# A graph and expert layer on one core: its final stage as one pipeline in fours

## The chip, the cores and the metric

The kernel runs on one core of one Trainium2 chip. A core has TensorE (PE, matmuls), VectorE (DVE), ScalarE (ACT), GpSimd (POOL), SyncE (SP, which here only issues transfers) and 16 DMA engines. The metric is device time in microseconds (us), the median of several executions. The kernel before takes 1803.41 us (three runs, 1802.33 to 1803.88).

## The reference, cut to what matters

6250 nodes of 256 channels pass a graph attention and a mixing block, and then a mixture of 16 experts, two of them per node, whose output is normalised and added:

```python
x = x + gnn(xn, edges, ...) + mix(xn, ...)
# ffn, on h = layernorm(x):
topk_vals, topk_idx = top_k(h @ gate_w + gate_b, 2)
topk_w = softmax(topk_vals)
moe = sum(topk_w[..., None] * sel, axis=2)     # sel: the outputs of the two chosen experts
y = h + moe
mu = mean(y, axis=-1); var = var(y, axis=-1)
x = x + (y - mu) / sqrt(var + 1e-5) * gamma + beta
```

The change concerns the lines from `moe` on. Everything ahead of them is the same in both kernels.

## The kernel before, in words

Nodes stand in 49 tiles (`TILES`) of 128 rows, the last with 106. The stage ahead of the final one runs the experts' matmuls and scatters each row's two expert outputs to `moe_d` in DRAM; it ends with a barrier of all engines. By then `work` holds h for every tile, and `acc` holds x with beta already added.

The final stage works in 7 groups (`GROUPS`) of 7 tiles (`G`). Per tile:

- SyncE loads the two expert outputs (128 x 512 f32, 256 KB) of a whole group into one of two buffers of `y_got` (`region` in the profile, L1988 and L1993). From group 2 on, a load waits until the group two before has been summed. After that load SyncE issues the store of a group two before (L2000), which waits for that group's last result. SyncE does all this in the order of the code.
- ScalarE writes two diagonal matrices of the tile's two shares (L2040, `share_diag`, four tiles deep).
- TensorE adds up h + share0 * y0 + share1 * y1 in PSUM: the identity times h (L2025), and two diagonals times the expert outputs (L2028). Two tiles share a bank. A group has four of the eight banks, so a group waits for the group two before to leave its banks (`stretched`).
- VectorE takes the statistics of the sum (`bn_stats`, L2061). For a whole group it then forms mean and variance with seven small operations (`layer_stats`, L228 to L235), each waiting for the one before. ScalarE takes the root (L2051) and VectorE the reciprocal (L2069). `final` makes (sum - mean) * gamma from PSUM for 7 tiles (L2073, which frees the banks), and then multiplies by the reciprocal root and adds `acc` for 7 tiles (L2077).

VectorE's order sets the stage: `spread_of(g)` with the seven small operations, `final(g - 1)`, `invert(g)`. So the banks of group g - 1 come free only after all sums of group g are there. GpSimd has nothing to do in this stage.

Of the kernel before, what the change touches and what calls it, by code (L numbers as in the profile page):

```python
# [7 lines left out]
P = 128  # L8
# [138 lines left out]
def build(nc, x, src, dst, gnn_W, a_src, a_dst, Wqkv, Wout, bout, gate_w, gate_b, w1, b1, w2, b2,  # L147
          gamma, beta, out):
    ctx = ExitStack()
    with ctx:  # L150
# [1134 lines left out]
        with ExitStack() as stage2:  # L1285
# [664 lines left out]
            with ExitStack() as stage:  # L1950
                def tmp(name, shape, dt=F32):
                    return stage.enter_context(nc.sbuf_tensor(name, shape, dt))

                stats = tmp("stats3", [P, TILES, 6])
                mean, rstd, small = (tmp(n, [P, TILES]) for n in ("mean3", "rstd3", "small3"))
                DIAGS = 4
                diag = tmp("share_diag", [P, DIAGS, 2, P])
                y_got = big[:, 0:2 * G * 2 * C].rearrange("p (b i q c) -> p b i q c", b=2, i=G, q=2)
                FIRST = (0, 1, 3, G)
                y_first = [sem(f"y_first{k}") for k in range(len(FIRST) - 1)]  # L1960
                y_in = [sem(f"y_in{b}") for b in range(2)]
                cb_dve = sem("cb_dve")
                var3_ready, sqrt3 = sem("var3_ready"), sem("sqrt3")
# [5 lines left out]
                LAST_STORES = ((0, 4), (4, 6))  # L1969

                PAIRS = -(-G // 2)

                def sum_of(t):
                    g, i = t // G, t % G
                    return bank[g % 2 * PAIRS + i // 2][:, (i % 2) * C:(i % 2 + 1) * C]

                def pair_end(t):
                    return t // G * G + min(t % G | 1, G - 1) + 1

                with nc.Block() as block:  # L1980
                    @block.sync
                    def _(sp):
                        def load(g):

                            full = G - 1 if g == GROUPS - 1 else G
                            if g == 0:
                                for k, (a, z) in enumerate(zip(FIRST, FIRST[1:])):
                                    sp.dma_start(y_got[:, 0, a:z, :, :].rearrange("p i q c -> p i (q c)"),  # L1988
                                                 moe_t[a:z, :, :, :].rearrange("t p q c -> p t (q c)")).then_inc(y_first[k], 16)
                                return  # L1990
                            if g > 1:
                                sp.wait_ge(summed, (g - 1) * G)
                            sp.dma_start(y_got[:, g % 2, 0:full, :, :].rearrange("p i q c -> p i (q c)"),  # L1993
                                         moe_t[g * G:g * G + full, :, :, :].rearrange("t p q c -> p t (q c)")).then_inc(y_in[g % 2], 16)
                            if full < G:
                                sp.dma_start(y_got[0:LAST, g % 2, full, :, :], moe_t[TILES - 1, 0:LAST, :, :]).then_inc(y_in[g % 2], 16)
# [111 lines left out]
```

## Time and profile before

| | us |
|---|---|
| median of three runs | 1803.41 |
| the profiled execution | 1805.25 |
| its span, first to last instruction | 1803.7 |
| final stage in the span, first load to the end | 1685.1 to 1803.7 |
| TensorE's first matmul and last sum of the stage | 1687.8 and 1784.7 |
| mean granted clock of TensorE over the span | 0.927 |

The page of the profile gives busy times as shares of the whole span, of which this stage is 6.6%. What the change can do is therefore read from views that are cut to the stage. In the timeline a row is one or several equal instructions in a run: its start, its length from the first's start to the last's end, and in square brackets the idle time ahead of it with what ended it. An engine's instructions overlap a little, so that the distance between two starts, not the length of one, is an instruction's price. An f32 matmul is two instructions. "DMA" lines have the share of the 16 DMA engines that is busy.

### The profile page before, as it was taken

The page shows a single profiled execution, that of the slowest core. Times are in us where ns is not written, and L with a number is a line of the kernel's source. Part 1 is how long each engine was busy: PE and PEld are TensorE (multiplying, and loading weights), DVE is VectorE, ACT ScalarE, POOL GpSimd, SP SyncE. Part 2 cuts the span into 40 slices and gives each one's busy share as a digit, 9 for nine tenths or more (in the row PEclk, how much of TensorE's full clock was granted, in tenths as well). Part 3 has the DMA queues.
Part 4 walks back from the last instruction along what each step waited for, and adds up shares of the span by engine and source line. Part 5 has one row for each costly group of instructions (what it writes and reads, how often), then busy time and mean ns, then how long its engine had stood idle before and what let it go on. Part 6 is the DMA issues. An engine that isn't in the chain of part 4 may idle for free. (4 is left out here: it accounts for less than half of the span.)

```text
span 1803.7 us, 34146 instructions
## 1 busy us (share of the span) xinstructions
PE 1501.3 (83%) x9917; PEld 1214.1 (67%) x9917; DVE 827.6 (46%) x2062; ACT 596.6 (33%) x1628; POOL 985.6 (55%) x979
## 2 busy tenths in 40 slices
PE   2896988888885999999999777543999999999774
PEld 2663545444454888877877666432999999999653
DVE  5685444434446565555554287650222222222265
ACT  1693222222222333323332055650333333333331
POOL 4365777777777777777777335452333333332000
PEclk8798999999998999999999887755999999999887
DMA  9666666666665545555555545436746678674353
GB/s 311 218 217 184 176 175 175 171 174 177 172 169 147 137 133 135 134 136 135 141 138 139 149 140 152 158 93 177 255 161 211 205 253 263 222 244 153 123 184 121
DMA packets 179791, 313.67 MB, mean 174 GB/s; under 512 B 24038, under 2 KB 119657, under 8 KB 179328
## 3 DMA queue, kind: packets, MB, share of 16 engines
q0 software_dynamic: 51872, 162.28, 32.3%
q1 hardware_dynamic: 125472, 148.21, 25.9%
q10 hardware_dynamic: 2400, 2.62, 0.5%
q8 instruction: 21, 0.34, 0.1%
q14 instruction: 26, 0.21, 0.0%
HBM read 315.57 MB, written 60.78 MB: 209 GB/s over the span
## 5 line engine op out<-in xcount | busy, mean ns | idle before, releaser
L735 POOL DMA_INDIRECT got<-table,idx x627 | 673.4, 1074 | 208.1 <-issue 145.7
L841 PE MATMUL bank<-got,onehot 128*128 128x264 bf16 x1881 | 293.0, 279 | 67.7 <-DMA got<-table,idx 66.0
L890 PE MATMUL bank<-region,kvz 128*128 128x264 bf16 x2352 | 306.4, 276 | 0.0
L841 PEld LDWEIGHTS bank<-got,onehot 128*128 128x128 bf16 x1881 | 172.8, 98 | 153.8 <-DMA got<-table,idx 97.3
L1926 POOL DMA_INDIRECT moe_d<-region,goal x114 | 111.9, 982 | 292.3 <-DVE region L1906 288.9
L890 PEld LDWEIGHTS bank<-region,kvz 128*128 128x128 bf16 x2352 | 226.9, 98 | 28.5
L1881 ACT ACTIVATE region<-bank,b1T 128x128 f32<-128x128 f32 x456 | 130.4, 368 | 337.9 <-PE bank L1837 337.9
L768 ACT CAST kvz<-bank 128x392 bf16<-128x392 f32 x256 | 124.5, 486 | 282.8 <-PE bank L879 282.0
L1906 DVE TENSOR_TENSOR region<-bank,b_bc 128x256 f32<-128x256 f32 x114 | 48.4, 425 | 329.0 <-PE bank L1847 329.0
L850 PE MATMUL bank<-kvz,region 128*128 128x512 f32 x392 | 183.5, 613 | 6.7 <-DVEq L966 6.4
L1556 POOL DMA_INDIRECT slots_x<-region,slot x98 | 97.5, 995 | 111.6 <-ACT region L1508 67.9
L1022 DVE TENSOR_TENSOR region<-iota_h,low_cols 128x512 bf16<-128x512 bf16 x128 | 89.3, 698 | 145.7 <-PE bank L879 144.8
L999 DVE TENSOR_REDUCE kv_var<-kvz 128x16 f32<-128x1024 f32 x49 | 59.8, 1220 | 188.9 <-ACT kvz L758 188.9
L850 PEld LDWEIGHTS bank<-kvz,region 128*128 128x128 f32 x392 | 73.3, 197 | 85.7 <-issue 77.1
L1023 DVE TENSOR_TENSOR region<-iota_k,key_cols 128x784 bf16<-128x784 bf16 x128 | 123.9, 968 | 0.0
L1837 PEld LDWEIGHTS bank<-region 128*128 128x128 f32 x928 | 115.0, 195 | 7.7 <-issue 4.8
L1837 PE MATMUL bank<-region 128*128 128x128 f32 x928 | 115.7, 279 | 4.2 <-DMA region<-in_L_ffn_w 4.2
L994 DVE TENSOR_TENSOR onehot<-iota_h,dst_cols 128x1280 bf16<-128x1280 bf16 x66 | 93.9, 1424 | 45.2 <-PE bank L841 45.2
L1837 PEld LDWEIGHTS bank<-region,kvz 128*128 128x128 f32 x896 | 108.8, 192 | 2.9
L1847 PE MATMUL bank<-region 128*128 128x256 f32 x464 | 109.6, 379 | 0.0
L1837 PE MATMUL bank<-region,kvz 128*128 128x128 f32 x896 | 109.1, 275 | 0.0
L1847 PE MATMUL bank<-kvz,region 128*128 128x256 f32 x448 | 106.0, 379 | 0.0
(292 smaller groups left out, 2077.5 us busy)
## 6 DMA issues: line engine op xcount, KB each, us to landing
region<-in_L_ffn_w SPq DMA_DIRECT2D x116, 512.0 KB
kvz<-in_L_ffn_w SPq DMA_DIRECT2D x112, 512.0 KB
region<-slots_x SPq DMA_DIRECT2D x114, 128.5 KB, 3.6
region<-xnT_d SPq DMA_DIRECT2D x98, 128.0 KB, 2.4
got<-table,idx POOLq DMA_INDIRECT x627, 3.3
region<-moe_d SPq DMA_DIRECT2D x5, 1792.0 KB, 9.9
table<-region SPq DMA_DIRECT2D x6, 1386.0 KB, 5.7
xnT_d<-xnT SPq DMA_DIRECT2D x49, 128.0 KB, 2.6
```

The source lines that it names most:

```text
L735: pool.indirect_dma_start(got[:, i, :, :].rearrange("p q c -> p (q c)"), None, table, bass.IndirectOffsetOnAxis(ap=idx[:, u, i:i + 1], axis=0)
L768: act.copy(pair_counts[u][:, :, 2 * QUAD * s:2 * QUAD * (s + 1)], bank[2 + s % 2][:, 0:2 * KEYS].rearrange("p (t n) -> p t n", t=TILES)).t ...
L841: m = pe.matmul(bank[u][:, 0:ROW], onehot[:, i, :], got[:, i, q, :], start=i == 0 and q == 0, stop=i == SLICES - 1 and q == PARTS - 1)
L850: m = pe.matmul(to[:, :], kv_x[:, b, c * P:(c + 1) * P], wkvT[:, c, o:o + INNER], start=c == 0, stop=c == 1)
L890: m = pe.matmul(bank[4 + u][:, 0:ROW], pair_counts[u][:, t, :], parts[:, t, q, :], start=t == 0 and q == 0, stop=t == TILES - 1 and q == P ...
L994: dve.tensor_tensor(onehot[:, a:z, :], over(iota_h[:, :], z - a), spread(dst_cols[:, bass.ds(j * SLICES + a, z - a)], P), ALU.is_equal).th ...
L1023: dve.tensor_tensor(key_hot[:, m % 2, :, :], over(iota_k[:, :], 4), spread(key_cols[:, at], KEYS), ALU.is_equal).then_inc(hot_ready, 1)
L1556: pool.indirect_dma_start(slots_x, bass.IndirectOffsetOnAxis(ap=slot[:, q, i:i + 1], axis=0), stage_x[:, i, q, :], None, bounds_check=SLOT ...
L1837: m = pe.matmul(bank[2 + b][:, f * P:(f + 1) * P], w1_s[i][:, c, f * P:(f + 1) * P], inT[:, b, c * P:(c + 1) * P], start=c == 0, stop=c == 1)
L1847: m = pe.matmul(bank[4 + b][:, 0:C], hid[:, b, f, :], w2_s[i][:, f, :], start=f == 0, stop=f == FC - 1)
L1881: a = act.activation(hid[:, b, f, :], bank[2 + b][:, f * P:(f + 1) * P], ACT.Relu, bias=b1T[:, bass.ds(e * FC + f, 1)])
L1926: pool.indirect_dma_start(moe_d, bass.IndirectOffsetOnAxis(ap=goal[:, m, :], axis=0), res[:, m % 4, :], None, bounds_check=2 * TILES * P - ...
```

## The change

The groups of seven go. Loads of two tiles (512 KB) run round a ring of 16 tiles with eight semaphores; a load waits until the two tiles sixteen before it are summed. Sums of two tiles each go round all eight banks, and TensorE waits, for each second tile from tile 16 on, until the two tiles sixteen before have been read. VectorE works in fours: four `bn_stats`, four `bn_aggr` (mean and variance of a tile in one instruction, in place of the seven small operations), then at once the four (sum - mean) * gamma of the same four, and then the four last operations of the four before. The reciprocal root comes from GpSimd: eps is added, and the sum raised to the power -0.5 in a second instruction. ScalarE only makes diagonals. Stores go out in fours (512 KB); SyncE puts the first behind load 13 (of 25), and one more behind each second load after it.

```diff
-                y_got = big[:, 0:2 * G * 2 * C].rearrange("p (b i q c) -> p b i q c", b=2, i=G, q=2)
+                RING, DIAGS, FOUR = 16, 4, 4
+                y_got = big[:, 0:RING * 2 * C].rearrange("p (i q c) -> p i q c", i=RING, q=2)
+                y_in = [sem(f"y_in{c}") for c in range(RING // 2)]
-                    return bank[g % 2 * PAIRS + i // 2][:, (i % 2) * C:(i % 2 + 1) * C]
+                    return bank[t // 2 % 8][:, (t % 2) * C:(t % 2 + 1) * C]
+                        def load(c):
+                            a, z = 2 * c, pair_end(2 * c)
+                            if c >= RING // 2:
+                                sp.wait_ge(summed, a - RING + 2)
...
+                        for c in range(PAIRS):
+                            load(c)
+                            if c >= RING // 2 + 5 and c % 2 == 1:
+                                store(*fours[stored])
+                                stored += 1
+                        for a, z in fours[stored:]:
+                            store(a, z)
 # tensor, in add_up(t):
-                            if g > 1:
-                                pe.wait_ge(stretched, pair_end(t - 2 * G))
+                            if t % 2 == 0:
+                                c = t // 2
+                                pe.wait_ge(y_in[c % (RING // 2)], 16 * (c // (RING // 2)) + 16)
+                                if t >= 16:
+                                    pe.wait_ge(stretched, t - 14)
 # scalar:
-                            group_rstd = rstd[:, g * G:(g + 1) * G]
-                            act.wait_ge(var3_ready, g + 1)
-                            act.activation(group_rstd, group_rstd, ACT.Sqrt).then_inc(sqrt3, 1)
+                    @block.gpsimd
+                    def _(pool):
+                        steps = Steps(pool, cb_pool)
+                        steps.done(pool.memset(halves[:, :], -0.5))
+                        for b, (a, z) in enumerate(fours):
+                            pool.wait_ge(var3_ready, b + 1)
+                            steps.done(pool.tensor_scalar(rstd[:, a:z], mv[:, a:z, 1], EPS, None, ALU.add))
+                            pool.tensor_tensor(rstd[:, a:z], rstd[:, a:z], halves[:, 0:z - a], ALU.pow).then_inc(rstd_ready, 1)
 # vector:
-                            layer_stats(dve, steps, stats, mean, rstd, small, at)
+                            for t in range(a, z):
+                                steps.go(dve.bn_aggr(mv[:, t, :], stats[:, t, :]))
+                            dve.wait_ge(cb_dve, steps.n)
                             dve.sem_inc(var3_ready, 1)
-                        def invert(g):
-                            group_rstd = rstd[:, g * G:(g + 1) * G]
-                            dve.wait_ge(sqrt3, g + 1)
-                            steps.done(dve.reciprocal(group_rstd, group_rstd))
-                        for g in range(1, GROUPS):
-                            spread_of(g)
-                            final(g - 1)
-                            invert(g)
-                        final(GROUPS - 1)
+                        for b, (a, z) in enumerate(fours):
+                            spread_of(a, z)
+                            stretch(a, z)
+                            if b > 0:
+                                final(b - 1)
+                        final(len(fours) - 1)
```

What VectorE has in a row before, from the second group's statistics on (`stats`, `mean`, `rstd`, `small` are the small per-tile numbers, `bank` is PSUM, `region` holds `work`):

```order
L2061 BN_STATS stats<-bank 128x6 x7
L228 TENSOR_TENSOR mean<-stats 128x7
L229 TENSOR_TENSOR small<-mean 128x7
L230 TENSOR_TENSOR rstd<-stats 128x7
L232 TENSOR_SCALAR rstd<-rstd 128x7
L233 SCALAR_TENSOR_TENSOR rstd<-small,rstd 128x7
L234 TENSOR_TENSOR mean<-stats 128x7
L235 TENSOR_SCALAR mean<-mean 128x7
L2073 SCALAR_TENSOR_TENSOR region<-bank,mean,gamma_bc 128x256 x7
L2077 SCALAR_TENSOR_TENSOR region<-region,rstd,acc 128x256 x7
L2069 RECIPROCAL rstd<-rstd 128x7
```

And what it has now, from the start of the stage (`mv` is mean and variance):

```order
L2054 BN_STATS stats<-bank 128x6 x4
L2057 BN_AGGR mv<-stats 128x2 x4
L2063 SCALAR_TENSOR_TENSOR region<-bank,mv,gamma_bc 128x256 x4
L2054 BN_STATS stats<-bank 128x6 x4
L2057 BN_AGGR mv<-stats 128x2 x4
L2063 SCALAR_TENSOR_TENSOR region<-bank,mv,gamma_bc 128x256 x4
L2071 SCALAR_TENSOR_TENSOR region<-region,rstd,acc 128x256 x4
```

The reads of PSUM now follow their own statistics, where they stood behind those of the next group; the operation that needs the reciprocal root stays one unit behind.

SyncE's transfers before, from the second group's load on (`moe_d` to `region` is a load, `region` to `out` a store):

```order
L1993 DMA region<-moe_d 128x7x512 x2
L2000 DMA out<-region 128x7x256
L1993 DMA region<-moe_d 128x7x512
L2000 DMA out<-region 128x7x256
L1993 DMA region<-moe_d 128x7x512
```

And now, from the first load on:

```order
L1989 DMA region<-moe_d 128x2x512 x14
L1997 DMA out<-region 128x4x256
L1989 DMA region<-moe_d 128x2x512 x2
L1997 DMA out<-region 128x4x256
L1989 DMA region<-moe_d 128x2x512 x2
L1997 DMA out<-region 128x4x256
```

Fourteen loads now stand ahead of the first store, and two between stores, where one large load stood.

## Rows read from the trace of the kernel before

**Rows 1.** The page: the span and the chain that ended last, by engine.

```profile
span 1803.7 us, 34146 instructions
...
PE 3%; DVE 1%; DMA 1%; issue 0%; SPq 0%; DVEq 0%
```

**Rows 2.** The chain in order of time, final stage: start us, us, what.

```profile
1685.08 2.64 DMA region<-moe_d
...
1760.21 12.72 DMA region<-moe_d
```

**Rows 3.** Waits from 1676 us on: us in total, times, longest us.

```profile
DVE stats L2061 <- PE bank L2028: 49.1, 25, 14.5
...
PE bank L2025 <- DMA region<-moe_d: 20.8, 3, 9.8
...
PE bank L2025 <- DVE region L2073: 10.3, 3, 4.1
```

**Rows 4.** Stretches of 2 us: busy time by engine, granted clock, DMA share, GB/s.

```profile
1688.00:1690.00 2.00, 2.00 (x5) 1.61 (x6) 0.00 (x0) 0.00 (x0) 0.00 (x0) 0.50 1.04 279
...
1694.00:1696.00 2.00, 2.00 (x11) 1.77 (x10) 0.38 (x2) 1.07 (x4) 0.00 (x0) 1.00 1.05 404
...
1708.00:1710.00 2.00, 0.53 (x3) 0.13 (x1) 1.30 (x7) 0.69 (x2) 0.00 (x0) 1.00 0.00 0
...
1718.00:1720.00 2.00, 2.00 (x11) 1.77 (x10) 0.33 (x1) 1.02 (x4) 0.00 (x0) 1.00 0.98 256
...
1724.00:1726.00 2.00, 0.00 (x0) 0.00 (x0) 2.00 (x6) 0.00 (x0) 0.00 (x0) 0.50 0.80 306
```

**Rows 5.** TensorE, timeline of the stage: start us, us, engine, line, operation.

```profile
1687.77 1.22 PE L2025 MATMUL bank<-region,ident 128*128 128x256 f32 x2 [9.80 <-DMA region<-moe_d]
...
1692.83 0.59 PE L2025 MATMUL bank<-region,ident 128*128 128x256 f32 x2
...
1701.89 0.59 PE L2025 MATMUL bank<-region,ident 128*128 128x256 f32 x2
```

**Rows 6.** VectorE, timeline: four ready statistics, and the end of the stage.

```profile
1716.35 1.50 DVE L2061 BATCH_NORM_STATS2 stats<-bank 128x6 f32<-128x256 f32 x4
...
1784.77 0.43 DVE L2061 BATCH_NORM_STATS2 stats<-bank 128x6 f32<-128x256 f32 x1 [0.53 <-PE bank L2028]
...
1786.47 0.17 DVE L235 TENSOR_SCALAR mean<-mean 128x7 f32<-128x7 f32 x1
1786.80 2.83 DVE L2073 SCALAR_TENSOR_TENSOR region<-bank,mean,gamma_bc 128x256 f32<-128x256 f32 x7 [0.15 <-DVE mean L235]
1789.54 2.85 DVE L2077 SCALAR_TENSOR_TENSOR region<-region,rstd,acc 128x256 f32<-128x256 f32 x7
1792.31 0.20 DVE L2069 RECIPROCAL rstd<-rstd 128x7 f32<-128x7 f32 x1
...
1795.29 2.85 DVE L2077 SCALAR_TENSOR_TENSOR region<-region,rstd,acc 128x256 f32<-128x256 f32 x7
```

**Rows 7.** VectorE in the first stage: last statistic of a group, aggregation.

```profile
36.91 0.42 DVE L577 BATCH_NORM_STATS2 stats<-acc 128x6 f32<-128x256 f32 x1
37.37 0.58 DVE L582 BATCH_NORM_AGGREGATE spread<-stats 128x2 f32<-128x6 f32 x7
```

**Rows 8.** GpSimd and VectorE in the first stage, timeline.

```profile
15.11 1.52 POOL L387 TENSOR_TENSOR root<-reach,halves 1x7 f32<-1x7 f32 x1 [7.84 <-DVE reach L572]
16.63 0.54 POOL L388 TENSOR_TENSOR root<-reach,halves 1x1 f32<-1x1 f32 x1
...
21.86 3.98 DVE L610 TENSOR_TENSOR region<-endsf,node_q 128x3584 f32<-128x3584 f32 x1
...
22.16 3.83 POOL L397 CAST below_h<-region 128x128 bf16<-128x128 f32 x1
```

**Rows 9.** DMA issues from 1676 us on: KB each, median us to landing.

```profile
region<-moe_d SPq DMA_DIRECT2D x1, 512.0 KB, 3.8
```

**Rows 10.** SyncE, the issues of the last store.

```profile
1798.19 0.62 SPq L2011 DMA_DIRECT2D out<-region  x1
```

## What the change was forecast to do

> **What bounds the kernel now.** I read the page's chain first. It holds only TensorE, VectorE and DMA, all of it from the final stage [rows 1]: the chain followed back from the end reaches that stage's first load, issued at 1685.08 [rows 2], and the change touches nothing ahead of it. So the question is what fills the 118.6 us from there to 1803.7. The waits of the stage come next: TensorE stands still 20.8 us in three waits for loads (one of them, 9.8 us, lies ahead of the first matmul) and 10.3 us in three waits for L2073, which frees the banks; VectorE waits 49.1 us for sums [rows 3]. No engine is full, they take turns. The longest piece of the chain is a load issued at 1760.21 that takes 12.72 us [rows 2], because it had to wait for a whole buffer of seven. The stretches of 2 us show what a pause costs TensorE beyond itself: its granted clock is 1.00 while it works, still 1.00 in the pause at 1708, and 0.50 by 1724, in the pause for a load [rows 4]. After that it restarts at the lower of the two levels (1.2 instead of 2.4 GHz).
>
> **TensorE after the change.** It still does 49 tiles of the same six instructions. Pace at full clock: from 1692.83 to 1701.89 it takes seven tiles, 1.294 us each [rows 5]. The first two take 5.06 us (1687.77 to 1692.83) at granted clock 0.50 [rows 4, 5]; these stay, since the stage still begins with an idle TensorE. The first load is now 512 KB instead of 256: 262 KB more at the 404 GB/s of a stretch with loads alone [rows 4] is 0.7 us. First matmul: 1687.77 + 0.7 = 1688.4. Last sum, if nothing stops it: 1688.4 + 5.06 + 47 x 1.294 = 1754.3, where it was 1784.7 [rows 6]. These 30.4 us are what it gains: 21.3 us of pauses (31.1 less the 9.8 at the start), 9.8 us of restarts at the low clock (1687.8 to 1784.7 is 96.9, less 21.3, less the 65.8 that remain), less the 0.7.
>
> Would something stop it? The banks: at tile t it needs tile t - 15 read; VectorE reads a four some 2.9 us behind its last sum, 2 to 3 tiles, so there are over ten tiles in hand. The diagonals: as before, four deep, and ScalarE loses seven roots; its table switch goes too, but lay beside TensorE's work. Both at zero. The loads: eight are in flight from the start (16 tiles). In the steady state SyncE issues load c when tile 2c - 15 is summed, 14 tiles or 18 us ahead of its use, where the 512 KB load landed 3.8 us after its issue [rows 9]. SyncE now issues 38 transfers instead of 15; its longest single issue in my rows is 0.62 us [rows 10], so 24 us at most over some 75. What is queued behind its waits: load 14 stands behind the store of the first four, which waits for their results. These come at about sum 8 plus 4.5 us, 1705.8; load 14 may go at sum 14, 1709.0, anyway, and is needed at 1727.1. That wait hides.
>
> DMA amount: 12.8 MB in, 6.4 MB out. A four is 1.05 + 0.52 MB, and in its 5.27 us (below) that asks for 298 GB/s. Loads alone ran at 404 GB/s, a load with a store beside it at 256 in its slowest full stretch and 306 in a later one [rows 4]. Even 256 GB/s for all 19.25 MB ends 75 us after the first byte (about 1686.2, an estimate: 262 KB at 404 GB/s and a tail ahead of the landing at 1687.7 [rows 2]), at 1761.4, which is before VectorE is done. I take no cost, bounds 0 and +3 us.
>
> The Trainium skill speaks against the smaller transfers (DMA: Bandwidth & Descriptors, section Bandwidth, measured there for transfers that GpSimd issues): they should be batched to 1 MiB or more to reach three quarters of the peak. By it 512 KB pieces would stay under 0.75 x 404 = 303 GB/s, just what is asked for; with the lead of 14 tiles the sum would hardly change. No run here shows single 512 KB transfers in a steady stream.
>
> **VectorE after the change.** Per four: four `bn_stats` when the sums are there: 1.50 us is the length of four, 0.43 of one, so a start every 0.36 [rows 6]; the last takes 0.46 to the next start [rows 7]: 1.54. Four `bn_aggr`: 4/7 of 0.58 [rows 7] is 0.33, and 0.20 for the two waits and the semaphore (L235's start to L2073's is 0.33 for an instruction of 0.17 [rows 6]): 0.53. Four L2063: 2.74 / 7 = 0.391 each, 1789.54 - 1786.80 [rows 6]: 1.56. Four L2071: 2.77 / 7 = 0.396, 1792.31 - 1789.54 [rows 6]: 1.58 and 0.03 for the wait. With 0.03 more for the next wait: 5.27 us a four. TensorE needs 4 x 1.294 = 5.18. They are all but equal, and VectorE is the slower by 0.09: the stage becomes a pipeline with VectorE as its pace.
>
> Walk: sum 12 is there at 1688.4 + 5.06 + 10 x 1.294 = 1706.4; behind it the pair's statistics (0.82), 0.53, 1.56 and 1.61 make 4.52, so 1711.0. Nine more fours at 5.27: 1758.4. (At TensorE's pace it would be 1757.6.) Then tile 48 alone: 0.46 + 0.32 + 0.39, the last operations of the four before 1.61, its own 0.51: 1761.7. Last result so far: 1795.29 + 2.85 = 1798.1 [rows 6]. From it to the end of the span 5.6 us pass (store issued at 1798.19 [rows 10], end at 1803.7 [rows 1]). That store is the same 106 rows, with a store of four tiles just ahead of it as now: 5.6 stays. Span 1767.3, less 36.4.
>
> **GpSimd's root.** A power of seven elements takes 1.52 us, of one 0.54 [rows 8]: 0.16 per element, so 1.03 for four. Adding eps is not in the trace for four elements; it is bounded by nothing and by the 3.83 us that a cast took [rows 8], and I take 0.54, the nearest row in size. With 0.2 for the handovers 1.8 us. Who waits: `final(b)`, which has the reads of b, `final(b-1)` and the whole front part of the next four ahead of it, 1.56 + 1.61 + 1.54 + 0.53 + 1.56 = 6.8 us of cover. Even with the cast's 3.83 in place of the 0.54 the chain is 5.1 us and fits. Only the last tile has less: 0.39 + 1.61 = 2.0 us of cover against 0.54 + 0.54 + 0.2 = 1.3. The cast of 128 columns ended with VectorE's L610 (22.16 + 3.83 = 25.99 against 21.86 + 3.98 = 25.84 [rows 8]), an operation with two SBUF inputs: GpSimd seems to be held while VectorE runs such a one, and L2071 is one. If the last power is held until `final(11)` is done, it costs 0 to 1.2 us at the end; I take 0, since the cover stands on measured lengths and the holding on one pair of rows, and keep the 1.2 for the range. The Trainium skill (GPSIMD Engine Reference, section Key points) says that GpSimd shares its SBUF interfaces with VectorE and contends with instructions that have two SBUF inputs; the trace's pair of rows agrees with it, 3.83 us for 128 columns. By it VectorE might be the one held; but L610's 3.98 us for 3584 columns is 1.11 ns a column, against 1.55 for the 0.396 us and 256 columns of L2077, so I see no loss on VectorE's side.
>
> **Sum.** 30.4 us from TensorE's pauses and restarts, and the tail behind the last sum shrinks from 13.4 (1784.7 to 1798.1) to 7.4 (1754.3 to 1761.7), 6.0. Together 36.4 off the profiled execution's 1805.25, i.e. 1768.9. Its time lies 1.84 above the median; against the median of 1803.41 the forecast is 1767.0.
>
> **Rivals.**
> A, VectorE slower than its starts say. In the new order each kind of operation comes in fours with waits between; if starts did not overlap at all, a four would cost 4 x (0.43 + 0.48 + 0.47) + 0.6 + 0.1 = 6.2 us, 0.95 more, over ten fours +9.5: 1776.5. Against it: the same operations overlapped behind satisfied waits in rows 6.
> B, the transfers set the pace. In pieces of 512 KB with two directions mixed, at half of the best rate (202 GB/s) 19.25 MB take 95 us: 1781.5, and 2.5 us for the last store's end, less 0.3: 1784. For it: 298 asked against 256 measured in one stretch. Against it: the transfers behind that 256 were a load and a store started together after a pause.
> C, slower than before: TensorE's clock. If the new rhythm, which hops from bank to bank with short waits, kept the clock at its low level, a tile would cost 5.06 / 2 = 2.53 us throughout: 49 x 2.53 = 124, last sum 1812.4, end about 1825. It decides from 29 tiles at the low level on (36.4 / 1.24). For it: the clock does fall in this stage [rows 4]. Against it: it fell only in pauses of 5 us and more and held through the 3.1 us at 1708, and the new order has no such pause. The Trainium skill (TensorE: Matmul & The Clock Gate, section A second HAM failure mode) tells of a kernel whose cycling through PSUM banks idled TensorE briefly and often enough to make the clock oscillate. The trace speaks against it so far, with 1.00 through short waits.
> D, the ring does not do what it says: SyncE's waits for results hold back loads, and TensorE's 21.3 us of pauses stay: 1767 + 21.3 = 1788. Needs a load 18 us late.
>
> **Chances.** The forecast 0.82 (its own range 1764.5 to 1771), A 0.07, B 0.06, C 0.03, D 0.02. The range reaches down for a VectorE at TensorE's pace and quicker small steps (-1) and the start's 0.7, up over the root's 1.2, the DMA's 3 and to the edge of A: 1764.5 to 1776. Faster by over 0.2% (3.6 us, about what a measurement of this kernel can tell from no change) 0.96: all but C and a stray; within 0.2% 0.01; slower 0.03.
>
> **What would show it.** TensorE: no wait for a load after the first, granted clock 0.50 only in its first 5 us, 1.29 us a tile, last sum near 1754. VectorE: fours start every 5.2 to 5.3 us, hardly any wait for sums from the third four on, none for the root except at the last tile. DMA 250 to 300 GB/s throughout. Wrong would be: waits `bank <- DMA region` inside the stage (B, D), starts of L2063 or L2071 more than 0.40 apart (A), a clock of 0.50 beyond the first two tiles (C), or waits of L2071 for GpSimd in every four.

## The result, and the profile after

The changed kernel takes 1764.08 us, the median of four runs (1762.33 to 1764.94), against 1803.41; the ratio is 0.9782, 95% interval 0.9765 to 0.9798. It is 39.3 us faster. Forecast were 1767.0 us and a range of 1764.5 to 1776: the time lies 0.4 us under the lower bound, and the gain 2.9 us over the one forecast (36.4).

| | before | after |
|---|---|---|
| median | 1803.41 | 1764.08 |
| profiled execution, its span | 1805.25, 1803.7 | 1764.94, 1763.4 |
| first load of the final stage issued | 1685.08 | 1682.09 |
| final stage, from there to the end of the span | 118.6 | 81.3 |

So of the 40.3 us between the two spans 37.3 lie in the final stage and 3.0 ahead of it, where both kernels have the same instructions.

The page after, the span and the chain that ended last, which answers to [rows 1]:

```profile
span 1763.4 us, 34203 instructions
...
DVE 3%; PE 1%; issue 0%; DMA 0%; DVEq 0%
```

The waits from 1676 us on (us in total, times, longest us), which answer to [rows 3]:

```profile
POOL rstd L2044 <- DVEq L2059: 56.9, 13, 12.2
...
DVE stats L2054 <- PE bank L2022: 18.2, 3, 14.9
...
PE bank L2019 <- DMA region<-moe_d: 11.2, 1, 11.2
```

TensorE had three waits for loads and three for the banks. Now it has one, for the stage's first load, and none for a bank. VectorE waited 49.1 us for sums, now 18.2 in three waits, one of them the 14.9 ahead of its first instruction. GpSimd's waits are idleness between its small jobs.

TensorE at the start of the stage (timeline: start us, us), answering to [rows 5]:

```profile
1686.14 1.22 PE L2019 MATMUL bank<-region,ident 128*128 128x256 f32 x2 [11.16 <-DMA region<-moe_d]
...
1688.87 0.66 PE L2019 MATMUL bank<-region,ident 128*128 128x256 f32 x2
...
1690.22 0.59 PE L2019 MATMUL bank<-region,ident 128*128 128x256 f32 x2
```

VectorE's timeline, one four behind the other, and the end, answering to [rows 6]:

```profile
1698.19 0.76 DVE L2054 BATCH_NORM_STATS2 stats<-bank 128x6 f32<-128x256 f32 x2 [1.51 <-PE bank L2022]
...
1702.68 1.46 DVE L2054 BATCH_NORM_STATS2 stats<-bank 128x6 f32<-128x256 f32 x4
1704.17 0.38 DVE L2057 BATCH_NORM_AGGREGATE mv<-stats 128x2 f32<-128x6 f32 x4
1704.69 1.66 DVE L2063 SCALAR_TENSOR_TENSOR region<-bank,mv,gamma_bc 128x256 f32<-128x256 f32 x4
1706.27 1.67 DVE L2071 SCALAR_TENSOR_TENSOR region<-region,rstd,acc 128x256 f32<-128x256 f32 x4
1707.85 1.46 DVE L2054 BATCH_NORM_STATS2 stats<-bank 128x6 f32<-128x256 f32 x4
...
1754.47 0.43 DVE L2054 BATCH_NORM_STATS2 stats<-bank 128x6 f32<-128x256 f32 x1
...
1755.73 2.07 DVE L2071 SCALAR_TENSOR_TENSOR region<-region,rstd,acc 128x256 f32<-128x256 f32 x5
```

From 1702.68 to 1707.85 it does four statistics, four aggregations, four L2063 and four L2071 with no wait long enough to show as one, 5.18 us, and so on to the end (ten fours from 1702.68 to 1754.47, 51.8 us). The last operations of the twelfth four and of tile 48 are one row of five.

GpSimd's last two jobs, answering to [rows 8], and SyncE's first and last transfers, answering to [rows 2, 10]:

```profile
1751.32 0.23 POOL L2044 TENSOR_SCALAR rstd<-mv 128x4 f32<-128x4 f32 x1 [3.83 <-DVEq L2059]
1751.62 1.03 POOL L2045 TENSOR_TENSOR rstd<-rstd,halves 128x4 f32<-128x4 f32 x1
1755.26 0.23 POOL L2044 TENSOR_SCALAR rstd<-mv 128x1 f32<-128x1 f32 x1 [2.61 <-DVEq L2059]
1755.58 0.58 POOL L2045 TENSOR_TENSOR rstd<-rstd,halves 128x1 f32<-128x1 f32 x1
```

```profile
1682.09 21.63 SPq L1989 DMA_DIRECT2D region<-moe_d  x14
...
1757.85 0.36 SPq L1995 DMA_DIRECT2D out<-region  x1
```

Eps takes 0.23 us and the power of four 1.03. One stretch of the busy middle (length, busy time of TensorE, its weight loads, VectorE, ScalarE, GpSimd; granted clock, DMA share, GB/s), answering to [rows 4]:

```profile
1704.00:1732.00 28.00, 28.00 (x131) 24.64 (x131) 26.91 (x89) 14.74 (x44) 7.57 (x12) 1.00 0.89 290
```

### The profile page after: what moved, and what is told of

It is laid out like the page before. It is cut to its first block and busy times, and to the rows that moved or that the text cites. A ratio compares the mean times of both kernels' runs of the same rounds, so it can differ in the third digit from the quotient of the medians.

```text
span 1763.4 us, 34203 instructions
## 1 busy us (share of the span) xinstructions
PE 1489.2 (84%) x9917; PEld 1206.7 (68%) x9917; DVE 821.6 (47%) x2055; ACT 594.0 (34%) x1620; POOL 1002.7 (57%) x1006
## 5 line engine op out<-in xcount | busy, mean ns | idle before, releaser
L1556 POOL DMA_INDIRECT slots_x<-region,slot x98 | 97.8, 998 | 108.0 <-ACT region L1508 64.8
L1837 PEld LDWEIGHTS bank<-region 128*128 128x128 f32 x928 | 114.5, 195 | 7.4 <-issue 4.6
L1837 PE MATMUL bank<-region 128*128 128x128 f32 x928 | 115.1, 278 | 4.0 <-DMA region<-in_L_ffn_w 4.0
L1837 PEld LDWEIGHTS bank<-region,kvz 128*128 128x128 f32 x896 | 108.8, 192 | 2.9
L1837 PE MATMUL bank<-region,kvz 128*128 128x128 f32 x896 | 109.1, 275 | 0.0
```

Source lines behind the costliest of these rows:

```text
L1556: pool.indirect_dma_start(slots_x, bass.IndirectOffsetOnAxis(ap=slot[:, q, i:i + 1], axis=0), stage_x[:, i, q, :], None, bounds_check=SLOT ...
L1837: m = pe.matmul(bank[2 + b][:, f * P:(f + 1) * P], w1_s[i][:, c, f * P:(f + 1) * P], inT[:, b, c * P:(c + 1) * P], start=c == 0, stop=c == 1)
```

## The experiments

Since whole times differ by more than the effects asked for (see the first experiment), I compare mainly the stage's length within one profile: from the issue of its first load to the end of the span. That is one execution each. The kernels that ran twice repeat their stage within 0.2 us. The two slow tiles at its start differ by up to 1.2 us without any edit, though, so differences of about 1 us between stages are not safe by themselves.

| kernel | first load issued | end of span | stage |
|---|---|---|---|
| before | 1685.08 | 1803.7 | 118.6 |
| before, again | 1687.45 | 1806.2 | 118.8 |
| changed | 1682.09 | 1763.4 | 81.3 |
| changed, again | 1680.39 | 1761.8 | 81.4 |
| loads only | 1685.05 | 1798.2 | 113.2 |
| all but the loads | 1681.31 | 1766.5 | 85.2 |
| root on ScalarE | 1682.85 | 1768.7 | 85.9 |
| late reads of PSUM | 1680.21 | 1762.8 | 82.6 |
| identity left out | 1686.48 | 1764.0 | 77.5 |
| L2063 left out | 1678.13 | 1758.2 | 80.1 |
| both left out | 1686.79 | 1747.0 | 60.2 |
| first load in two | 1684.22 | 1765.1 | 80.9 |
| and warmed | 1683.26 | 1763.5 | 80.2 |
| and warmed longer | 1691.99 | 1770.7 | 78.7 |

### Where 3 us ahead of the stage come from: both kernels again

No edit.

> The kernel before, unchanged. The changed kernel's profile gained 3.0 us ahead of the final stage (its first load of that stage is issued at 1682.09, before at 1685.08), where both kernels have the same instructions. Theory 1, spread: the stages ahead differ by some us from execution to execution, so this profile puts that load anywhere from 1682 to 1687, and the time ratio is 1.000 with an interval that covers 1. Theory 2, something of the change shortens what stands ahead (code or its place): this profile gives 1685.08 within 0.5 us.

> The changed kernel, unchanged. Spread: the first load of the final stage anywhere from 1682 to 1687, the stage from it to the end 81.3 us within 1 us, time 1762 to 1768. Something of the change: first load at 1682.1 within 0.5 us again. Also told apart: the first two tiles of the stage took 4.08 us here against 5.06 before; if the clock's rise falls by chance, this number moves.

Measured: the kernel before once more, ratio 1.0004 (0.9986 to 1.0022), its stage begins at 1687.45, 2.4 us later than in the first profile, and lasts 118.8 us. The changed kernel again: ratio 0.9796 (0.9768 to 0.9824), the stage begins at 1680.39 and lasts 81.4 us. So the stage repeats within 0.2 us, and its beginning does not. After these two and the next two kernels it looked as if GpSimd's new part had to do with it (without it 1685.1, 1687.5, 1685.1, with it 1682.1, 1680.4, 1681.3). Later profiles undid that: without the part 1682.85, with it 1686.48, 1686.79, 1684.22 and, last, 1691.99. In fourteen profiles the stage begins anywhere from 1678.1 to 1692.0, whatever the kernel. Over all runs the kernel before ran 64 times from 1798.3 to 1811.1 us (mean 1805.4), the changed one ten times from 1762.3 to 1775.1 (mean 1766.4): 38.9 us apart, with a standard error of 1.3. The stage's 37.3 us are within 1.3 standard errors of that.

Where the spread arises is seen in part: the expert stage, from its first matmul (L1837) to the first load of the final stage, took 435.2, 435.0, 434.6 and 435.0 us in the two profiles of before and the two of changed, in that order. The first scatter of the gate stage (L1556) already began at 1062.8, 1065.6, 1065.7 and 1057.8. So much of it is older than that, in the graph stages. The first profile of the changed kernel is also shorter in two later places: 161.1 us from the first to the last of such scatters where the others have 164.0, 163.5 and 164.2, and 20.7 us from the last of them to the first expert matmul where the others have 23.1, 23.4 and 23.4. Why, no run here tells.

### The loads alone

```diff
-                y_got = big[:, 0:2 * G * 2 * C]...      # two buffers of seven tiles
+                y_got = big[:, 0:RING * 2 * C]...       # ring of sixteen tiles, loads of two
```

> The kernel before with the ring of sixteen loaded tiles in pairs alone (groups of seven, banks, VectorE's order and the root as before). By my sum the pauses for loads (about 11 us inside the stage) and the slow restarts go, and the waits for the banks stay: a group costs 12.1 us (as from 1699.5 to 1711.6 before), the last sum comes at 1708.5 + 0.7 + 5 x 12.2 = 1770, the end 19.0 later, 1789; TensorE's clock stays at 1.00 after its first 5 us. A rival that the loads were all of it gives 1764 to 1770; that they were nothing without the order, 1800 to 1804.

Measured: median 1800.83 us, ratio 0.9969 (0.9951 to 0.9986), stage 113.2: 5.4 us less than before, where I had expected some 15. The waits for loads inside the stage are gone, but now every group from the third on waits for the banks, 15.2 us in five waits where there were 10.3 in three, and the clock did not stay up. Stretches of 2 us of this kernel (columns as above):

```profile
1708.00:1710.00 2.00, 1.19 (x6) 0.71 (x4) 1.40 (x5) 1.32 (x4) 0.00 (x0) 1.00 0.72 252
...
1712.00:1714.00 2.00, 1.72 (x7) 1.47 (x8) 2.00 (x6) 0.00 (x0) 0.00 (x0) 0.83 0.13 48
1714.00:1716.00 2.00, 2.00 (x6) 1.64 (x5) 2.00 (x7) 0.69 (x2) 0.00 (x0) 0.50 0.03 8
1716.00:1718.00 2.00, 2.00 (x9) 1.67 (x8) 1.73 (x6) 0.69 (x2) 0.00 (x0) 0.81 0.43 15
```

TensorE pauses for a bank for 3.1 us (1709.2 to 1712.3), restarts, and its granted clock falls about a microsecond later (0.83 over the stretch of the restart, 0.50 in the next, 0.81 in the one after), for some 3.5 us in all. A fall to 0.50 comes with each of the five waits for a bank. A group costs 14.0 us (1712.28 to 1726.26), not 12.1; over five groups these 1.9 us a group are the whole of the 9.3 by which the saving fell short. What I had read off a single pause of before, that the clock holds through 3.1 us, is not so, and the trace of before already had a row against it, TensorE's next wait for a bank:

```profile
1740.67 1.19 PE L2025 MATMUL bank<-region,ident 128*128 128x256 f32 x2 [3.07 <-DVE region L2073]
```

The pause is as long as the one at 1708, but the two instructions behind it take 1.19 us instead of 0.59. The restart behind the 4.1 us that end at 1755.64 is slow too (1.22 us).

### All but the loads

The changed kernel with the loads of before (one of 1792 KB a group, asked for when the group two before is summed).

> The changed kernel with the loads of before (two buffers of seven tiles, one load of 1792 KB a group, issued when the group two before is summed); banks, fours, bn_aggr, root on GpSimd and stores in fours as changed. A load lands 7 to 10 us after its issue and is wanted 7 x 1.294 = 9.1 us after it, so TensorE waits 0 to 3 us at each of five groups, partly with the low clock behind it: 1767 to 1780. If the transfer's size mattered more than its lead (1 MiB rule), this kernel would be as fast as the changed one or faster.

Measured: median 1770.2 us, ratio 0.9811 (0.9778 to 0.9844), stage 85.2, 3.9 us more than changed. Only one load came late. TensorE's waits (timeline):

```profile
1743.24 1.20 PE L2028 MATMUL bank<-region,ident 128*128 128x256 f32 x2 [2.20 <-DMA region<-moe_d]
```

It waited 2.2 us for the load of the last group, and the low clock followed (1.20 us in place of 0.59 in the row); VectorE stood 4.1 us behind it. The load's lead decides, as expected; the larger transfer brought nothing. The loads alone are worth 5.4 us, all but the loads 33.4 (118.6 less 85.2), both together 37.3, 1.5 less than the sum of the two. The ring of loads is the small part. The 33.4 us belong to units of four tiles, two more tiles of room, `bn_aggr` in place of the seven small operations and the root on GpSimd together.

### The place of VectorE's reads

```diff
                             spread_of(a, z)
-                            stretch(a, z)
                             if b > 0:
+                                stretch(*fours[b - 1])
                                 final(b - 1)
+                        stretch(*fours[-1])
```

> The changed kernel with VectorE's reads of PSUM (L2063) put back behind the statistics of the next four, as before the change; all else as changed. If it is the room (eight banks, sixteen tiles) that took away TensorE's waits, the stage from its first load to the end stays at 81 to 82 us, since TensorE comes back to a bank only 16 tiles later. If the earlier place of the reads did it, waits of TensorE for L2063 come back, 3 us each and a slower clock behind them: over 90 us.

Measured: stage 82.6 us (one execution, 1764.32 us), 0.6 over what was expected; no wait for a bank:

```profile
DVE stats L2054 <- PE bank L2022: 20.0, 4, 15.0
...
PE bank L2019 <- DMA region<-moe_d: 10.7, 1, 10.7
```

So it isn't the earlier reads that take the waits for banks away. What is left is room, though not more banks, since the kernel before used all eight too. With its groups of seven, two groups fill 14 tiles, all the room it had, before VectorE reads the first sum; two fours fill 8 of 16, even with the late reads. That the smaller unit counts for more here than the two tiles of room is argued from the code; no run has the one without the other.

The 1.3 us more lie at the end. In the changed kernel VectorE does its first four L2063 while it waits for sums anyway; here the four are done later, and the last four stand behind the last statistics. From the statistics of tile 48 to the last result it takes 5.0 us (1752.68 to 1757.69) instead of 3.3 (1754.47 to 1757.80); from there to the end of the span it takes 5.1 us instead of 5.6.

### Which engine is the pace

Three kernels that leave work out.

```diff
-                            pe.matmul(to, ident[:, :], work[:, t, 0:C], start=True, stop=False)   # no_identity
```

> The changed kernel without the product of the identity and h (so h is missing from the sums; a third of TensorE's work of the stage is left out). If VectorE is the pace, a four still costs 5.18 us and the stage from its first load to the end gets only the faster start, 77 to 80 us; if TensorE is the pace, it loses 0.43 us a tile, 49 x 0.43 = 21, and is about 60.

Measured: stage 77.5 us. VectorE's fours start every 5.14 us, with no wait between (1698.58 to 1703.72):

```profile
1698.58 1.41 DVE L2053 BATCH_NORM_STATS2 stats<-bank 128x6 f32<-128x256 f32 x4
...
1703.72 1.42 DVE L2053 BATCH_NORM_STATS2 stats<-bank 128x6 f32<-128x256 f32 x4
```

```profile
1732.34 3.69 PE L2021 MATMUL bank<-region,share_diag 128*128 128x256 f32 x16 [1.44 <-issue]
```

TensorE, a third of its work lighter, waits 1.44 us ahead of four tiles, and such starts stand 5.14 us apart (1727.20, 1732.34), VectorE's own distance: the banks are full ahead of VectorE. Of the 3.8 us 3.4 are the faster start (from the first load to the third four 17.2 us instead of 20.6), and 0.4 are ten fours at 5.14 instead of 5.18.

```diff
-                            stretch(a, z)                                                         # no_stretch
-                                dve.scalar_tensor_tensor(work[:, t, 0:C], work[:, t, 0:C], rstd[:, t:t + 1], acc[:, t, 0:C],
+                                dve.scalar_tensor_tensor(work[:, t, 0:C], sum_of(t), rstd[:, t:t + 1], acc[:, t, 0:C],
```

TensorE here waits for VectorE's last operation to free a bank, instead of for L2063.

> The changed kernel without L2063: the last operation reads the sum from PSUM itself, so that the mean is not taken away and gamma is missing. VectorE then has 3.6 us a four. If VectorE alone is the pace, the stage shortens by 12 x 1.57 = 19 to 62 us; if the two are equal, as my sum has it, TensorE holds it at 5.18 us a four and only the work behind the last sum goes: 76 to 78 us.

Measured: stage 80.1 us; I expected 76 to 78. VectorE waits for sums in fourteen places, 36.0 us in all:

```profile
DVE stats L2054 <- PE bank L2022: 36.0, 14, 15.7
```

```profile
1681.83 1.22 PE L2019 MATMUL bank<-region,ident 128*128 128x256 f32 x2 [10.81 <-DMA region<-moe_d]
...
1746.63 0.59 PE L2019 MATMUL bank<-region,ident 128*128 128x256 f32 x2
```

From the first matmul of tile 0 to the first of tile 48 are 64.8 us; the first two tiles took 5.2 of them (1681.83 to 1687.06), against 4.08 in the profile of the changed kernel. That is 1.2 us of the miss; the rest lies behind the last sum (1748.1 to 1752.6, 4.5 us), for which I had allowed less.

Where VectorE alone is full its four takes 5.14 us, where TensorE alone is full 5.18, and the changed kernel takes 5.18. So TensorE is the pace there, by 0.04 us a four. It shows in the statistics, which are 1.41 us for four here and 1.46 in the changed kernel. The last four there:

```profile
1748.93 1.03 PE L2022 MATMUL bank<-region,share_diag 128*128 128x256 f32 x4
1749.29 1.46 DVE L2054 BATCH_NORM_STATS2 stats<-bank 128x6 f32<-128x256 f32 x4
```

The code lets the third statistic start when the sum of the fourth tile is there. That sum ends at 1749.96, and the third statistic starts at 1749.99, 0.36 us behind the second, where the distance is 0.33 with the identity left out. In all twelve fours, in both profiles of the changed kernel, it starts 0.04 us behind that sum. VectorE stays 3.2 us behind TensorE from the third four to the last: its fours start at 1702.68 and 1749.29, the sums of their first tiles end at 1699.45 and 1746.07. A slower engine would fall back. The wait is too short to stand as one in the views.

> Both left out, the product with the identity and L2063: TensorE 3.45 us and VectorE 3.6 us a four, so that the transfers (1.57 MB a four) would have to run at 436 GB/s. This shows what the loads of 512 KB with stores beside them can give: at the 386 GB/s of the first eight loads the stage is about 62 us, at 310 GB/s (a load and a store together before) 19.25 MB take 62 us and the stage is 67 to 69, at 256 GB/s 80.

Measured: stage 60.2 us, shorter than the shortest I had named. VectorE's fours start 3.55 us apart (1702.99 to 1706.54). The transfers, loads of 512 KB with stores of 512 KB among them:

```profile
1700.00:1724.00 24.00, 24.00 (x113) 21.13 (x112) 22.64 (x82) 19.33 (x56) 8.76 (x14) 1.00 1.06 388
```

388 GB/s over 24 us. So the lower figure of before, 256 GB/s in one stretch, was no limit of loads with stores among them.

### The root on ScalarE

```diff
+                            steps.done(dve.tensor_scalar(rstd[:, a:z], mv[:, a:z, 1], EPS, None, ALU.add))
...
+                                act.activation(rstd[:, a:z], rstd[:, a:z], ACT.Sqrt).then_inc(rstd_ready, 1)
...
+                            steps.done(dve.reciprocal(rstd[:, a:z], rstd[:, a:z]))
```

> The changed kernel with the root as before: VectorE adds eps and takes the reciprocal, ScalarE the square root between diagonals; GpSimd has no part in the final stage. Two things are asked. The stage from its first load to the end (81.3 us as changed): if VectorE is the pace, its two more small operations (0.20 + 0.23 us a four) lengthen it by 12 x 0.43 = 5.2 to 86.5 us; if TensorE is, it stays at 81 to 82. And the start of the stage: the two profiles with GpSimd's part in it began it at 1682.1 and 1680.4, old_loads at 1681.3, the three without at 1685.1, 1687.5 and 1685.1; if GpSimd's code has to do with it, this one begins at 1685 or later, if it is spread, anywhere from 1680 to 1687.

Measured: median 1768.46 us, ratio 0.9804 (0.9784 to 0.9824), stage 85.9 us, 4.6 more than changed, 0.38 a four (5.2 and 0.43 expected). The added instructions, each with the one behind it:

```profile
1700.26 0.17 DVE L2058 TENSOR_SCALAR rstd<-mv 128x4 f32<-128x4 f32 x1
1700.59 1.66 DVE L2063 SCALAR_TENSOR_TENSOR region<-bank,mv,gamma_bc 128x256 f32<-128x256 f32 x4 [0.15 <-DVE rstd L2058]
1702.16 0.17 DVE L2069 RECIPROCAL rstd<-rstd 128x4 f32<-128x4 f32 x1
1702.37 1.67 DVE L2072 SCALAR_TENSOR_TENSOR region<-region,rstd,acc 128x256 f32<-128x256 f32 x4
```

Its fours start 5.55 us apart:

```profile
1703.96 1.42 DVE L2053 BATCH_NORM_STATS2 stats<-bank 128x6 f32<-128x256 f32 x4
...
1753.89 1.42 DVE L2053 BATCH_NORM_STATS2 stats<-bank 128x6 f32<-128x256 f32 x4
```

The two small instructions add 0.41 us to VectorE's own 5.14, and 0.37 of it comes back against the changed kernel's 5.18. Now VectorE is the pace: it starts its fours 3.6 us behind the sum of their first tile at first and 7.0 at the end (sums at 1700.31 and 1746.93), and the statistics are back at 1.42. So what GpSimd takes over is worth 4.6 us here, because without it VectorE would be slower than TensorE.

### The start of the stage: three versions

```diff
+                                for t, s in ((0, y_first), (1, y_in[0])):                          # first_one
+                                    sp.dma_start(y_got[:, t, :, :]..., moe_t[t, :, :, :]...).then_inc(s, 16)
...
+                        for _ in range(12):      # warm_start: behind the last expert; 15 in warm_longer
+                            pe.matmul(bank[7][:, 0:C], ident[:, :], work[:, 0, 0:C], start=True, stop=True)
...
+                        for _ in range(6):       # and ahead of the first sum
+                            pe.matmul(bank[7][:, 0:C], ident[:, :], work[:, 0, 0:C], start=True, stop=True)
```

> The changed kernel with the first pair loaded as two single tiles. The first tile then lands 2.6 to 2.8 us after its issue (as the single tile of before did) instead of 3.7 to 4.0: the stage from its first load to the end 80.0 to 80.5 instead of 81.3 us. If the start is not on the path (VectorE full from the third four on only), it stays at 81.3.

Measured: median 1767.22 us, ratio 0.9812 (0.9783 to 0.9842), stage 80.9. The first matmul came 2.56 us after the first load (1684.22 to 1686.78), 1.5 us sooner than in the changed kernel, but the first two tiles took 5.07 us:

```profile
1686.78 1.22 PE L2029 MATMUL bank<-region,ident 128*128 128x256 f32 x2 [9.66 <-DMA region<-moe_d]
...
1689.50 1.06 PE L2029 MATMUL bank<-region,ident 128*128 128x256 f32 x2
...
1691.85 0.59 PE L2029 MATMUL bank<-region,ident 128*128 128x256 f32 x2
```

Of the 1.5 us only 0.4 stayed, because this time the slow start lasted a microsecond longer.

> As first_one, and TensorE multiplies the identity with tile 0 into an unused bank (result thrown away), 12 times behind the last expert and 6 times at the start of the final stage, so that its clock is not allowed to fall before the first sum. If the low clock of the first two tiles is on the path, the stage is 1.4 to 2.5 us shorter again, 78 to 79 us, with the granted clock at 1.00 in its first tiles. If VectorE alone sets the stage, no more than 1 us; if the extra products hold up the barrier or the first sum, it gets longer.

Measured: median 1768.71 us, ratio 0.9809 (0.9786 to 0.9832), stage 80.2: missed. TensorE worked up to 1681.3 and from 1683.3, and its clock fell when the second group of products was under way:

```profile
1680.00:1682.00 2.00, 1.34 (x7) 0.83 (x5) 0.00 (x0) 0.00 (x0) 0.97 (x1) 1.00 0.01 0
...
1684.00:1686.00 2.00, 2.00 (x6) 1.60 (x6) 0.00 (x0) 1.75 (x6) 0.00 (x0) 0.53 0.82 243
1686.00:1688.00 2.00, 2.00 (x7) 1.61 (x6) 0.00 (x0) 0.00 (x0) 0.00 (x0) 0.61 1.09 267
```

```profile
1676.00 5.34 PE L1870 MATMUL bank<-region,ident 128*128 128x256 f32 x24
1683.32 4.51 PE L2038 MATMUL bank<-region,ident 128*128 128x256 f32 x12 [1.98 <-PEq L1770]
1687.67 0.60 PE L2031 MATMUL bank<-region,ident 128*128 128x256 f32 x2
```

The six products (twelve instructions) took 4.4 us instead of 2.6 and ran over the landing of the first tile. Here the fall came with a pause of 2.0 us.

> As warm_start with 15 thrown-away products behind the last expert instead of 12 (and 6 at the start of the final stage). In warm_start TensorE stood still for 2.0 us between the two groups, its granted clock was 0.53 soon after, the six took 4.4 instead of 2.6 us and ran over the landing of the first tile. Three more fill 1.3 us of the pause. If the pause is what lets the clock fall, the six now take 2.6 us at 1.00, the first sum begins 2.7 us after the first load, and the stage from its first load to the end is 78 to 78.8 us (80.2 in warm_start, 80.9 in first_one). If 0.7 us of pause are enough for the fall, or if the barrier waits for TensorE, it stays at 80 us or more. The whole time can't show this: the stages ahead spread by more.

Measured: stage 78.7 us, within what was expected; median 1765.04, ratio 0.9774 (0.9754 to 0.9795).

```profile
1684.72 6.64 PE L1870 MATMUL bank<-region,ident 128*128 128x256 f32 x30
1692.05 2.83 PE L2038 MATMUL bank<-region,ident 128*128 128x256 f32 x12 [0.69 <-PEq L1770]
1694.81 0.70 PE L2031 MATMUL bank<-region,ident 128*128 128x256 f32 x2
...
1696.21 0.59 PE L2031 MATMUL bank<-region,ident 128*128 128x256 f32 x2
```

```profile
1692.00:1694.00 2.00, 1.95 (x9) 1.78 (x10) 0.00 (x0) 1.97 (x7) 0.10 (x1) 1.00 0.30 89
```

With a pause of 0.7 us the clock stayed at 1.00, and the first two tiles took 2.7 us. This is the shortest stage of a whole kernel, 2.6 us under the changed one's, in one profile. Its median time does not tell it from the changed kernel's: the stages ahead spread by more. In that profile the stage began at 1691.99, and not because the barrier waited for the thrown-away products: the first load comes 10.7 us behind the start of the last 16 matmul instructions of the experts, as it does in before (1674.35 to 1685.08).

## Why the prediction missed, point by point

- **What is ahead of the stage.** This is the step that failed: "the change touches nothing ahead of it", from which I let the first load stay at 1685.08 with nothing for it in the range. That nothing is touched holds; that it takes the same time does not. In the profile after it was 3.0 us shorter, of the 3.9 us by which the span missed the 1767.3 forecast; the other 0.9 are the stage. The step from the profiled execution to the median, for which I took the 1.84 us of before, was 0.86 after, so 2.9 us of the miss are left in the median. The run times shown ran over 1.6 us, and the profiled execution lay 1.84 us above their median; both should have told me that two single medians can differ by a microsecond or two for nothing. Over all runs the spread is 13 us, and a second six runs of the changed kernel have a median of 1767.70, inside the range. That the median of the first four lies 0.4 us outside is therefore partly the luck of the draw. The terms named for the range's lower end (-1 and -0.7) reach only to 1765.3; the rest down to 1764.5 has no term.
- **The stage.** Forecast 82.2 us, measured 81.3 and 81.4 (saving 36.4, measured 37.3). It came so near in part by luck, since two misses at the start, +0.7 and -1.0, offset each other. Its terms, in the first profile: first load to first matmul 3.3 forecast, 4.05 measured (the pair landed 4.0 us after its issue, not 2.6 + 0.7); the two slow tiles 5.06, measured 4.08 (1686.14 to 1690.22), in other profiles 4.4 to 5.2, so the term is a draw; VectorE's four 5.27, measured 5.18, which over the nine fours of the walk is 0.8 us. It was mis-sized in the four statistics, 1.49 us from their start to the next (1702.68 to 1704.17) instead of 1.54, and in the small waits.
- **TensorE's pauses and restarts.** As forecast: no wait for a bank or a load after the first, 1.294 us a tile, clock 1.00 between.
- **VectorE as the pace.** This step was wrong as well, though it cost little. I had VectorE slower by 0.09 us a four, 5.27 against 5.18. By itself it takes 5.14 (identity left out), so that TensorE is the pace at 5.18 and VectorE keeps a constant distance behind it. Right was that the two are all but equal. So little lies between them that the two small instructions of the root turn the order round: 5.55 us a four, and 4.6 us on the stage.
- **The root on GpSimd.** Hidden, as forecast; the power of four took 1.03 us, the number worked out from powers of seven and of one. Eps took 0.23, not the 0.54 taken. The last tile's root waits for nothing either: 1755.58 + 0.58 = 1756.2, while the four L2071 ahead of it run until 1757.3. It is the one power that ran beside L2071, and took 0.58 us against the 0.54 of the first stage [rows 8]: the holding that I kept 1.2 us for did not show.
- **The transfers.** No cost, as forecast. The reason was weaker than needed: I called 256 GB/s the slow case; with TensorE's and VectorE's work cut they ran at 388. My count of SyncE's issues was off, 38 now against 19 before and not 15; nothing hangs on it. By the rule of the Trainium skill that I cited (DMA: Bandwidth & Descriptors, section Bandwidth) pieces under 1 MiB should stay below three quarters of the peak. The trace differs: 388 GB/s with pieces of 512 KB, against 404 in the best stretch of before. Here the measurement decides. The rule was measured on transfers that GpSimd issues, and these are SyncE's with several in flight.
- **Rivals.** A, B and D did not come: L2063 and L2071 start 0.393 and 0.395 us apart, one wait for a load. C did not come either, but one of my arguments against it was false: "it fell only in pauses of 5 us and more and held through the 3.1 us". In before itself it was low behind the pauses of 3.07 and 4.1 us that end at 1740.67 and 1755.64, in the kernel with the ring of loads alone behind every pause of 3.0 to 3.1 us, and in others once behind one of 2.0 and one of 2.2. What goes with the high clock in the changed kernel is that TensorE has no pause. The Trainium skill's kernel whose clock oscillated while it cycled through PSUM banks (TensorE: Matmul & The Clock Gate, section A second HAM failure mode) has no likeness here: TensorE goes round all eight banks at a granted clock of 1.00 (1704 to 1732).

## What to carry to other kernels

Read a gain off the stage that is changed, within one profile, and give the range of the whole time the spread of everything else, which two profiles of the same kernel show and one does not. Where two engines hand work back and forth, the room between them has to be larger than the units that are in hand at once. Here two units of seven filled all 14 places and two units of four fill 8 of 16; that this counts is argued, as said above. With the ring of loads that took away the pauses and the slow restarts behind them; which instruction comes first mattered little. Once the two run side by side, look which of them has slack and how much: here VectorE had 0.04 us a four. What is added beyond that counts in full. So moving small instructions to an idle engine pays even at three times their length (1.26 us on GpSimd for 0.41 on VectorE).

## What the runs showed of the hardware that I had not expected

- TensorE's clock can fall when a pause is over and the engine is at work again: in the ring of loads alone about a microsecond behind the restart at 1712.3, for some 3.5 us. It fell with pauses of 3.1 and 2.2 us and, in the two warmed kernels, with one of 2.0 us, not with one of 0.7 us; and in before of two pauses of 3.1 us one (at 1708) was followed by no fall [rows 4], the other, up to 1740.67, by a slow restart. What decides between these, no run here tells.
- After an idle start the first two tiles, at the low clock for most or all of them, took 4.08, 4.4, 5.06, 5.07 and 5.2 us, in kernels with the same instructions there, a difference of 1.2 us that no edit made.
- Loads and stores of 512 KB in turn on one queue moved 388 GB/s for 24 us; loads alone reached 404 in the best 2 us shown of before [rows 4].
- The stages ahead of the final one, identical in all kernels but for the thrown-away products of the two warmed ones, ended 1678 to 1692 us after the start.
